# A causal-attention stage's scores by row-tiled matmuls, and its upper triangle zeroed on GpSimd

### Which function is being tuned?

```python
# first stage: x is (8, 512, 128), 16 heads of 8
q, k, v = ((x @ W.T).reshape(B, T, 16, 8) for W in (Wq, Wk, Wv))
wei = einsum('bqhd,bkhd->bhqk', q, k) * 128 ** -0.5
wei = where(tril(ones((T, T))), wei, -inf)
out = einsum('bhqk,bkhd->bqhd', softmax(wei, -1), v).reshape(B, T, C)
x = layernorm(x + out)
# second stage: 6 layers of windowed attention and a gated MLP on x; then
x = layernorm(x + second_stage(x))
```

### What does the change do?

The copies `kz` and the function that writes them go. A head's scores are matmuls over its own 32 rows, each at its own row position in the array; the two heads of a call of `scores` stand next to each other, and their mask matmuls behind them. The shifted scores get no mask matmul; instead GpSimd zeroes, after the exponential, the entries of a quad's diagonal block whose key lies behind the query, two heads at a time, and `results1` waits for it. `results1` of a quad moves behind the last two shifted matmuls of the next quad. GpSimd's part of the first layernorm (`pow`) comes between the cuts of the next batch element, with the loop over batch elements written out.

```diff
-            with pool.Fori(0, B) as b:
+            def cut(n, q, half):
+
+                pool.wait_ge(exp1_done, n * GH + 2 * half + 2)
+                diag = p1[:, q % 2, 2 * half:2 * half + 2, 0:P]
+                pool.affine_select(diag, diag, [[0, 2], [1, P]], ALU.is_ge, 0.0, base=0,
+                                   channel_multiplier=-1).then_inc(cut1_done, 1)
+
+            def power(b):
                 pool.wait_ge(ln1_chain, b * 5 + 3)
                 pool.tensor_tensor(rs1[:], vv1[:], neghalf[:, 0:NT], ALU.pow).then_inc(rs1_done, 1)
+
+            def attend(b):
+                for q in range(QUADS):
+                    for half in range(2):
+                        cut(b * QUADS + q, q, half)
+                    if q == 1 and b:
+                        power(b - 1)
+
+            for b in range(B):
+                attend(b)
+            power(B - 1)
...
-            def single_heads(nb, g):
-
-                dve.wait_ge(lo1_done, nb * (2 * G1) + 2 * g + 2)
-                need(dve, st1_done, (nb - 1) * (QUADS * GH) + (g + 1) * (NT * GH))
-                for r in range(GH):
-                    last = nc.vector.tensor_scalar(kz[:, g, r, :], qk1[:, 1, g, :], parts[:, 3 + r:4 + r], None, ALU.mult)
-                last.then_inc(kz_done, 1)
-
...
-                        if m % 2 and m // 2 < G1 - 1:
-                            single_heads(b + 1, m // 2)
...
-                    single_heads(b + 1, G1 - 1)
...
                 if x == 0:
-                    pe.wait_ge(kz_done, b * G1 + g + 1)
                     if g == 0:
                         pe.wait_ge(lo1_done, (b + 1) * (2 * G1))
                 need(pe, mx1_done, b * (G1 * MAXES) + g * MAXES + x - 1)
                 for r in range(2 * half, 2 * half + 2):
-                    nc.tensor.matmul(banks[:, r, 0:(i + 1) * P], qk1[:, 0, g, i * P:(i + 1) * P],
-                                     kz[:, g, r, 0:(i + 1) * P], start=True, stop=False)
+                    head = slice(SLOT * r, SLOT * r + SLOT)
+                    nc.tensor.matmul(banks[:, r, 0:(i + 1) * P], qk1[head, 0, g, i * P:(i + 1) * P],
+                                     qk1[head, 1, g, 0:(i + 1) * P], start=True, stop=False, tile_position=(SLOT * r, 0))
+                for r in range(2 * half, 2 * half + 2):
                     last = nc.tensor.matmul(banks[:, r, i * P:(i + 1) * P], identb[:], maskb[:, 4 * WIN:4 * WIN + P],
                                             start=False, stop=True)
                 last.then_inc(s1_done, 1)
...
-                nc.tensor.matmul(banks[:, 4 + r % 2, 0:T - k * P], kz[:, g, r, k * P:(k + 1) * P],
-                                 qm1[:, g % 2, k * P:T], start=True, stop=False)
-                nc.tensor.matmul(banks[:, 4 + r % 2, 0:P], identb[:], maskb[:, 4 * WIN + P:4 * WIN + 2 * P],
-                                 start=False, stop=True).then_inc(st1_done, 1)
+                head = slice(SLOT * r, SLOT * r + SLOT)
+                nc.tensor.matmul(banks[:, 4 + r % 2, 0:T - k * P], qk1[head, 1, g, k * P:(k + 1) * P],
+                                 qm1[head, g % 2, k * P:T], start=True, stop=True,
+                                 tile_position=(SLOT * r, 0)).then_inc(st1_done, 1)
...
                 pe.wait_ge(exp1_done, n * GH + GH)
+                pe.wait_ge(cut1_done, 2 * n + 2)
...
                     shifted(b, q, 0)
                     shifted(b, q, 1)
-                    if q:
-                        results1(b, q - 1)
                     if g + 1 < G1:
                         scores(b, g + 1, 2 * k + 1)
                     if ahead:
@@ -1035,6 +1038,8 @@
                             project(b + 1, m)
                     shifted(b, q, 2)
                     shifted(b, q, 3)
+                    if q:
+                        results1(b, q - 1)
```

More of the change, by code:

```diff
@@ L93, in constants @@
     at_max = np.arange(P)[:, None] % SLOT == MAXROW
-    slots = np.arange(P)[:, None] // SLOT == np.arange(P // SLOT)[None, :]
-    parts = np.concatenate([-(row == 1).astype(f), at_max.astype(f) - (row == 2), at_max.astype(f), slots], 1).astype(f)
+    parts = np.concatenate([-(row == 1).astype(f), at_max.astype(f) - (row == 2), at_max.astype(f)], 1).astype(f)
     return {
@@ L147, in build @@
         neghalf = sb("neghalf", [P, H])
-        parts = sb("parts", [P, 3 + GH])
+        parts = sb("parts", [P, 3])
         w1nat = sb("w1nat", [P, 3, C])
@@ L189, in build @@
                               for i in range(4))
-        kz = heads_qk[:].bitcast(F16).rearrange("p (g r t) -> p g r t", g=G1, r=GH)
         ss = sb("ss", [P, 2 * HH])
@@ L229, in build @@
         xt1_done, xt1_copied = sem("xt1_done"), sem("xt1_copied")
-        pj1_done, hi1_done, lo1_done, kz_done = sem("pj1_done"), sem("hi1_done"), sem("lo1_done"), sem("kz_done")
+        pj1_done, hi1_done, lo1_done = sem("pj1_done"), sem("hi1_done"), sem("lo1_done")
         v1_done, v1_copied = sem("v1_done"), sem("v1_copied")
@@ L233, in build @@
             sem("s1_done"), sem("mx1_done"), sem("neg1_done"), sem("mt1_done"), sem("qm1_done"))
-        st1_done, exp1_done, pv1_done, ot1_copied, on1_done, rl1_done, part1_done = (
+        st1_done, exp1_done, pv1_done, ot1_copied, on1_done, rl1_done, part1_done, cut1_done = (
             sem("st1_done"), sem("exp1_done"), sem("pv1_done"), sem("ot1_copied"), sem("on1_done"), sem("rl1_done"),
-            sem("part1_done"))
+            sem("part1_done"), sem("cut1_done"))
         ln1_chain, stats1_done, rs1_done = sem("ln1_chain"), sem("stats1_done"), sem("rs1_done")
@@ L743, in _ @@
                 low_part(0, m)
-                if m % 2:
-                    single_heads(0, m // 2)
             for x in range(MAXES):
```

### What did one profiled run look like?

The page is one execution under the profiler, slowest core; times in us unless marked ns, Lnnn a source line. Parts: engine busy times, 40 slices in busy tenths (PEclk is TensorE's granted clock), DMA queues, the critical chain, the costliest instruction groups (busy, mean ns, idle before and its releaser), DMA issues.

```text
span 4063.9 us, 104655 instructions
## 1 busy us (share of the span) xinstructions
PE 3803.4 (94%) x39020; PEld 2328.5 (57%) x39020; DVE 3516.5 (87%) x4720; ACT 2949.0 (73%) x4841; POOL 2339.6 (58%) x1242
## 2 busy tenths in 40 slices
PE   7887868999999999999999999999999999999995
PEld 3444435666666666666666666666666666666663
DVE  5656658999999999999999999999999999999995
ACT  4444446878777787877778777877778787777873
POOL 1000026766666666667666666666676666666662
PEclk9889989999999999999999999999999999999997
DMA  2000002222232222222222222222222222222221
GB/s 66 3 5 3 3 12 57 59 59 61 59 82 62 59 59 60 74 72 58 60 60 60 80 64 59 61 58 69 77 59 59 60 59 76 68 60 60 60 59 34
DMA packets 282819, 224.92 MB, mean 55 GB/s; under 512 B 68342, under 2 KB 275828, under 8 KB 282356
## 3 DMA queue, kind: packets, MB, share of 16 engines
q1 hardware_dynamic: 282356, 218.70, 21.2%
HBM read 21.33 MB, written 2.10 MB: 6 GB/s over the span
## 4 chain that ended last, share of the span: by engine, by line
issue 42%; POOL 34%; DVE 14%; PE 5%; ACT 4%; POOLq 0%; DVEq 0%; ACTq 0%
POOL rn L415 17%; POOL heads_qk L404 15%; DVE heads_qk L794 3%; DVE heads_qk L801 3%; DVE mx L767 2%; POOL cl L412 2%; DVE lsum L820 1%; PE banks L1109 1%; DVE on L779 1%; PE banks L1157 1%; DVE qkr L813 1%; DVE fh L830 1%; ACT kT L585 1%; DVE sm L771 1%; ACT fg L599 1%
## 5 line engine op out<-in xcount | busy, mean ns | idle before, releaser
L404 POOL TENSOR_TENSOR heads_qk<-heads_qk,tab 128x1024 f32<-128x1024 f32 x384 | 1016.2, 2646 | 427.2 <-ACT heads_qk L526 427.0
L415 POOL TENSOR_TENSOR rn<-cl,neghalf 128x16 f32<-128x16 f32 x384 | 1127.4, 2936 | 32.0
L1086 PE MATMUL banks<-wqkv,stream 128*128 128x512 f32 x1536 | 727.7, 596 | 1.8 <-ACT stream L474 1.3
L549 ACT ACTIVATE pr<-sm 128x512 f32<-128x512 f32 x384 | 242.3, 631 | 441.3 <-DVE sm L771 440.8
L813 DVE TENSOR_TENSOR qkr<-heads_qk,rn 128x1024 f32<-128x1024 f32 x384 | 487.3, 1269 | 59.9 <-POOL rn L415 55.5
L526 ACT ACTIVATE heads_qk<-banks 128x1024 f32<-128x1024 f32 x384 | 393.3, 1024 | 195.6 <-PE banks L1086 191.1
L585 ACT ACTIVATE kT<-banks 64x512 f32<-64x512 f32 x768 | 451.6, 588 | 70.1 <-PE banks L908 60.1
L801 DVE TENSOR_TENSOR heads_qk<-heads_qk 128x1024 f32<-128x1024 f32 x384 | 470.4, 1225 | 15.4 <-POOL heads_qk L404 2.3
L785 DVE TENSOR_REDUCE ss<-heads_qk 128x16 f32<-128x1024 f32 x384 | 464.4, 1209 | 8.0 <-ACT heads_qk L531 8.0
L794 DVE TENSOR_TENSOR heads_qk<-heads_qk,tab 128x1024 f32<-128x1024 f32 x384 | 466.4, 1215 | 0.8 <-issue 0.8
L908 PEld LDWEIGHTS banks<-ident,qkr 128*128 128x128 f32 x3072 | 352.2, 141 | 187.2 <-issue 168.5
(11 more groups left out here) (135 smaller groups left out, 7047.8 us busy)
## 6 DMA issues: line engine op xcount, KB each, us to landing
p_vwin<-vn SPq DMA_DIRECT2D x1536, 64.0 KB, 2.1
qv<-vn SPq DMA_DIRECT2D x768, 64.0 KB, 2.1
qv<-vn SPq DMA_DIRECT2D x1344, 32.0 KB, 1.9
wqkv<-in_L_ffn_Wqkv_dram SPq DMA_DIRECT2D x12, 768.0 KB, 5.2
wo<-in_L_ffn_Wo_dram SPq DMA_DIRECT2D x6, 512.0 KB, 4.2
xin<-in_L_attn_x_dram SPq DMA_DIRECT2D x8, 256.0 KB, 2.8
w<-in_L_ffn_W_dram SPq DMA_DIRECT2D x6, 341.0 KB, 3.3
out_dram<-y SPq DMA_DIRECT2D x4, 256.0 KB, 2.3
```

Source lines behind the costliest of these rows:

```text
L404: pool.tensor_tensor(qs_.rearrange("p (a h) d -> p a h d", a=2), raw.rearrange("p (a h) d -> p a h d", a=2), tab[:, l % 2, 2 * j + 1, :].r ...
L415: pool.tensor_tensor(rn[:], cl[:], neghalf[:], ALU.pow).then_inc(rn_done, 1)
L1086: last = nc.tensor.matmul(QK[:, i, :], stream[:, batch(b, at, P)], wqkv[:, i * INNER + hf * 512:i * INNER + hf * 512 + 512], start=True, s ...
```

### What were the times without the change?

| | |
|---|---|
| time, median of 3 | 4056.77 us |
| profiled execution, its own time | 4065.69 us |
| span of the profile | 4063.9 us |
| first stage in the span | about 25 to 570 us, 8 batch elements, some 68 us each |
| busy in 150 to 565 us (415 us): TensorE, VectorE, ScalarE, GpSimd | 338.20, 259.47, 196.28, 6.06 us |
| granted TensorE clock in 150 to 565 us | 0.93 |
| the same in 410.0 to 426.4 us, and in 455 to 480 us | 1.00 and 0.89 |
| in 150 to 550 us: VectorE's maxima wait for the scores | 76.3 us |
| the same: TensorE's scores wait for maxima (weight load and matmul) | 40.3 and 14.1 us |
| the same: ScalarE's exponentials wait for the shifted scores | 207.5 us |

### What was expected?

The prediction took the first stage as bound by a ring of TensorE, maxima and exponentials, VectorE alone pacing between batch elements, with the second stage untouched. Sum: 4056.8 - 21 (TensorE) - 9 (copies) = 4027 us, range 3990 to 4062.

### Faster or slower?

Slower: a run takes 2.3% more time than it did.

The changed kernel takes 4157.06 us (median of 4 runs, 4156.03 to 4159.12); the kernel before, run beside it, 4064.47 us. The ratio is 1.0233, 95% interval 1.0209 to 1.0258: about 2.3% slower, outside the predicted range.

What follows compares the result with a forecast made beforehand.

Steps and rivals of the forecast that it cites:

- a ring of TensorE, VectorE's maxima and ScalarE's exponentials: First stage: no engine saturated, TensorE busiest at 338 of 415 us, maxima waiting 76 us and exponentials 207 us.
- a TensorE term taken at a constant clock: First stage: 64 us less TensorE time, of which a third, 21 us, was counted as gain.
- the dropped masks: First stage, behind the shifted scores: 512 mask matmuls removed, holding TensorE for about 29 us in all.
- the heads side by side: First-stage scores: two heads of a call in their row tiles save 1.1 us in each of 32 groups, 35 us.
- a lower clock as the strongest way to the slower side: First stage: TensorE with less to do clocks at 0.80, not 0.93, adding 55 us, about 4085 us; slower had chance 0.13.
- VectorE's copies: First stage: 0.35 us a copy goes, only the last group's four on the path, 9 us over 8 elements.
- The cut on GpSimd: First stage: 256 added cuts of 2x128 entries, estimated at 0.5 to 0.9 us each, at no cost.
- moved results: First stage: moving the results only shifts which gap between shifted pairs they fill, and leaves the cuts time; no cost.

### Why was the prediction wrong?

The main cause: a head's matmuls over its own 32 rows leave TensorE at 1.2 GHz for most of the first stage. The same kernel with these matmuls over all 128 rows (their number, columns, order and waits unchanged; it sums four heads' scores) took 4063 us, against 4157 for the changed kernel and 4061 for the kernel before. So by the medians the rows alone cost 94 us, and all else in the change came to about nothing.

- **What bounds the stage.** It was read rightly as a ring of TensorE, VectorE's maxima and ScalarE's exponentials. In a ring, though, an engine at half its clock becomes the one that paces: a middle group (the second or third group of four heads of a batch element) went from 13.04 us with TensorE busy for 10.86 us at 2.4 GHz to 16.91 us with 15.66 us at 1.2 GHz.
- **The step that failed: a TensorE term taken at a constant clock.** The prediction took 64 us off TensorE for the dropped masks and the heads side by side, counted a third of it as gain without a reason for the third, and kept the clock at 0.93. The clock fell to 0.62 in 150 to 550 us. The prediction did name a lower clock as the strongest way to the slower side, but for TensorE having less to do, at 0.80 and 4085 us, as part of a chance of 0.13. (Its 55 us on top of 4027 give 4082, and they stretch only the 415 us that were read, of a stage of some 545.) Having less to do isn't what the runs show: with the masks kept and only the heads' matmuls on 32 rows the clock was 0.60 and the time 4305 us, and with the masks gone and the matmuls on 128 rows it was 0.88.
- **Clock or gaps.** Turning from row tiles to full rows or back costs about 0.1 us of TensorE each time, at either clock. That is the second thing that the prediction left out: a pair of 384-column scores and its gap take 0.26 us at 2.4 GHz where the columns side by side need 0.16, and one behind the other 0.32. But with two row-tiled matmuls of 128 columns put ahead of each call of scores in a kernel on 128 rows, 16 turns in a middle group where the changed kernel has 24, the clock in a middle group stayed at 1.00, and the time rose by 21 us, the added matmuls with them. And where the clock of the changed kernel rose halfway through a middle group, the rest of that group took 6.32 us at 1.00; the same part took 8.02 us in a group at 0.50, and 6.38 us at 1.00 in the kernel on 128 rows. So at full clock the turns eat what the pairs save, and what the changed kernel loses in that part is the clock's. That the same holds of all the 4.3 us between 12.62 us (128 rows) and 16.91 us is inferred from this half.
- **VectorE's copies.** Forecast as 9 us, only the four of the last group on the path. The kernel with copies and padded keys, otherwise that on 128 rows, took 4082 us for 4063, 19 us or twice the term. But the spans of the two profiles differ by only 4.6 us, and most third groups of the one with copies ran at 0.87, those of the other at 1.00. The direction was right; the size of the copies is not settled.
- **The cut on GpSimd.** It was forecast to cost nothing, and at 408 ns each little waits for it: weight loads of the results, 7.7 us in 150 to 550 us. But the same queue holds the pow of the layernorm, which the change put behind the cuts of quad 1. VectorE's norm then waited about 3.2 us for it in each batch element, and the next maxima stood behind the norm. With the pow moved behind the first cut the kernel on 128 rows fell from 4063 to 4045 us, with a clock of 0.94 for 0.88. The prediction costed the cut and not the place of what shares its queue.
- **The masks behind the shifted scores.** At a clock of 1.00, a middle group took 13.04 us before, 12.70 us without these masks (with the cut and the later results, the copies kept) and 12.62 us without the copies too. In that last kernel the last group of a batch element then ran in part at the low clock, 28.21 us at 0.88, where the one read before took 26.72 us at 1.00. The missing masks alone don't explain it: with the pow early and the masks just as absent, the clock in 150 to 550 us was 0.94.
- **The sum.** By the medians, from 4061 us: -19 for the copies, +18 for the pow, +94 for the 32 rows, and +3 for masks, cut and moved results, which is what is left over and was not measured by itself: 4157 us.

The Trainium skill, page "TensorE: Matmul & The Clock Gate", section "What's actually happening", says that the clock follows how busy the engine has been of late. By listed busy time this case differs, 93% at the low clock on 32 rows and 83% at the high one on 128, and the measurement decides: here the profile's busy share doesn't tell which clock was granted. The Trainium skill, same page, section "The mechanism", says that a weight load overlaps matmuls in flight only where their row groups differ. The trace of the changed kernel agrees: the mask's load over all rows stands behind a row-tiled pair, with weight loads idle for 0.44 us ahead of it. The kernel before differs, and the measurement decides: its mask load at 421.72 us (third line) ran beside a matmul of scores over the same 128 rows, which held TensorE from 421.71 to 421.93 us.

```profile
321.70 0.10 PEld L952 LDWEIGHTS banks<-qv 32*128 32x128 f16 x2 [1.24 <-DVE mx L664]
322.24 0.13 PEld L955 LDWEIGHTS banks<-maskb,identb 128*128 128x128 bf16 x2 [0.44 <-issue]
...
421.72 0.10 PEld L951 LDWEIGHTS banks<-maskb,identb 128*128 128x128 bf16 x1
```

What stays open: the runs show that the 32 rows keep the clock low, not how. Four heads at a time, in all four row positions, do occur in the changed kernel (two shifted heads and the scores of two others from 318.80 us on), in a group at 0.50 throughout; whether more of that would lift the clock was not tried. And why the clock falls in some last groups on 128 rows is only seen, not explained.

### What carries over to other kernels?

Before packing matmuls into row tiles, ask what they do to TensorE's clock: padding with zero rows looked like waste here, and with it the engine ran mostly at 2.4 GHz, worth more than the side-by-side matmuls. Don't alternate row tiles and full-row matmuls in short bursts, as each turn costs about 0.1 us. And when an in-order engine gets new work, look at what stood in its queue already and who waits for that.

### What was not expected of the hardware?

- Row-tiled matmuls of 32 rows, two or four at a time, leave the granted clock at 0.50 for whole groups of 17 us in which TensorE is listed busy 93% of the time; the same groups over 128 rows run at 0.87 to 1.00.
- The gap at a turn between row tiles and full rows doesn't scale with the clock: about 0.1 us at 1.2 and at 2.4 GHz.
- 64.5 us of GpSimd cuts in 400 us, at 408 ns for 2x128 entries, left VectorE's durations as they were (a maximum of 1024 elements took 1223 ns before and 1219 ns after).
